# Attention weights of the fourth head turned by DMA transposes in a graph-attention layer

**Profile.** One profiled execution on the slowest core, in us unless ns is written; L12 is line 12 of the kernel. 1 busy time (PEld: TensorE's weight loads), 2 busy tenths in 40 slices (PEclk: granted clock), 3 DMA queues, 4 the chain that ended last, 5 costly groups with the idle time before them and its releaser, 6 DMA issues.

```text
span 441.4 us, 8608 instructions
## 1 busy us (share of the span) xinstructions
PE 427.3 (97%) x3664; PEld 361.3 (82%) x3664; DVE 381.2 (86%) x436; ACT 378.7 (86%) x311; POOL 0.7 (0%) x6
## 2 busy tenths in 40 slices
PE   8889979799999999999999999999999999999997
PEld 6544425788898989898989898989899898989896
DVE  3997489899999999898989899998999999999620
ACT  6466799899999998989898989898989999898510
POOL 0000000000000000000000000000000000000000
PEclk9999999999999999999999999999999999999999
DMA  8500749999999999999989899989998999995900
GB/s 283 219 0 3 294 136 154 276 180 217 187 223 200 233 187 217 173 228 178 223 172 215 180 221 173 227 156 237 167 214 170 205 191 193 211 192 109 208 8 14
DMA packets 209942, 80.30 MB, mean 182 GB/s; under 512 B 200800, under 2 KB 206944, under 8 KB 207216
## 3 DMA queue, kind: packets, MB, share of 16 engines
q1 hardware_dynamic: 209760, 79.74, 85.3%
q10 hardware_dynamic: 144, 0.01, 0.0%
HBM read 27.27 MB, written 2.13 MB: 67 GB/s over the span
## 4 chain that ended last, share of the span: by engine, by line
PE 81%; DVE 7%; ACT 6%; DMA 3%; SPq 1%; issue 1%; DVEq 0%
PE f_ps L327 70%; PE tp L306 6%; PE tp L294 4%; ACT e L432 2%; DMA wt<-in_x_dram 2%; DVE ht L590 2%; ACT e L424 1%; DMA adj_sb<-in_adj_dram 1%; ACT rows L448 1%; PE f_ps L270 1%; DVE e L618 1%; DVE rows L637 1%; DVE stats L535 1%; ACT ht L412 1%; SPq L198 1%; DVE e L574 1%
## 5 line engine op out<-in xcount | busy, mean ns | idle before, releaser
L327 PE MATMUL f_ps<-ht,wt 128*128 128x256 f16 x3072 | 338.3, 273 | 2.3 <-DVE ht L590 2.3
L327 PEld LDWEIGHTS f_ps<-ht,wt 128*128 128x128 f16 x3072 | 300.5, 98 | 37.4 <-DVE ht L590 2.6
L618 DVE CUSTOM_DVE_ANT_0 e<-e,adj_sb 128x2048 f32<-128x2048 f32 x64 | 146.1, 2283 | 5.3 <-ACT e L424 1.9
L432 ACT ACTIVATE e<-e,neg_max 128x2048 f32<-128x2048 f32 x64 | 127.5, 1992 | 1.1 <-DVE neg_max L618 1.1
L424 ACT ACTIVATE e<-dst_rows,src_col 128x2048 f32<-128x2048 f32 x64 | 127.5, 1993 | 0.6 <-DMA dst_rows<-dst_dram 0.6
L637 DVE SCALAR_TENSOR_TENSOR rows<-e,rows 128x2048 f16<-128x2048 f32 x48 | 110.0, 2291 | 16.9 <-ACT rows L448 16.4
L448 ACT ACTIVATE rows<-e 128x2048 f16<-128x2048 f32 x33 | 63.1, 1912 | 0.9
L440 ACT ACTIVATE wt<-tp 128x1024 f16<-128x1024 f32 x32 | 30.9, 1017 | 22.6 <-PE tp L306 22.6
L294 PE MATMUL tp<-adj_sb,rows 128*128 128x512 f16 x192 | 43.3, 379 | 6.0 <-DVE ht L590 5.2
L625 DVE SCALAR_TENSOR_TENSOR wt<-tp,wt 128x1024 f16<-128x1024 f32 x32 | 37.6, 1216 | 6.1 <-ACT wt L440 6.1
L294 PEld LDWEIGHTS tp<-adj_sb,rows 128*128 128x128 f16 x192 | 17.9, 98 | 30.0 <-DVE ht L590 8.6
(11 more groups left out here) (52 smaller groups left out, 69.1 us busy)
## 6 DMA issues: line engine op xcount, KB each, us to landing
adj_sb<-in_adj_dram SPq DMA_DIRECT2D x16, 1024.0 KB, 6.1
dst_rows<-dst_dram SPq DMA_DIRECT2D x4, 1024.0 KB, 8.0
x_out<-in_x_dram SPq DMA_DIRECT2D x16, 128.0 KB, 2.9
out_dram<-x_out SPq DMA_DIRECT2D x16, 128.0 KB, 2.5
wt<-in_x_dram SPq DMA_DIRECT2D x3, 512.0 KB, 8.1
wt<-rows SPq DMA_TRANSPOSE x96, 4.5
e<-in_L_gnn_W_dram SPq DMA_DIRECT2D x2, 512.0 KB, 5.7
rows<-in_L_gnn_a_dram SPq DMA_DIRECT2D x1, 1024.0 KB, 10.8
```

Of the source, the lines that this page charges most:

```text
L327: last = pe.matmul(f_ps[:, h, 0:D], weights(t, h)[:, w_part, c, :], ht[:, ht_part, c, h * D:(h + 1) * D], start=(c == 0 and w_part == ht_p ...
L432: nc.scalar.activation(e[:, h, :], e[:, h, :], ACT.Exp, bias=neg_max[:, h:h + 1], scale=-1.0, accum_out=row_sum[:, t % 2, h:h + 1]).then_i ...
L618: nc.vector.tensor_tensor_reduce(e[:, h, :], e[:, h, :], adj_sb[:, t % 2, :], -1.0, FLT_MAX, ALU.add, ALU.min, neg_max[:, h:h + 1]).then_i ...
```

**Timings so far.**

| what | before |
|---|---|
| median of 3 runs | 444.44 us (444.34 to 446.25) |
| profiled execution | 443.15 us, span 441.4 us |
| TensorE busy | 427.3 us (97%) |
| VectorE busy | 381.2 us (86%) |
| ScalarE busy | 378.7 us (86%) |
| transposes of head 3 on TensorE (L306) | 256, 30.6 us busy |
| DMA transposes | 96, median 4.5 us from issue to landing |
| queue of SyncE: time of its packets | 85.3% of 16 engines' span |
| granted TensorE clock | full in all slices |

**Computes.**

```python
h = jnp.maximum(_layernorm(x, axis=-1), 0.0)          # x: (2048, 256)
ht = (h @ W).reshape(N, 4, 256).transpose(1, 0, 2)
src = jnp.einsum('hnd,hd->hn', ht, a_src)
dst = jnp.einsum('hnd,hd->hn', ht, a_dst)
e = jax.nn.leaky_relu(src[:, :, None] + dst[:, None, :], 0.01) + adj[None]
att = jax.nn.softmax(e, axis=-1)                       # (4, 2048, 2048)
out = x + jnp.einsum('hij,hjd->hid', att, ht).mean(axis=0)
```

**Modification.** Head 3 takes the path of the other heads in every tile but the first: its rows are split into `rows16` and turned by two DMA transposes, issued at the start of the next tile's round. `rows16` keeps three places, and the four heads use them in turn (`slot`, `turn_count`) instead of one place for each of three heads. The transposes of head 3 on TensorE and the split from PSUM stay in tile 0 alone. The waits on semaphores are by place instead of by head.

```diff
     TILES = N // P
     KC = F // P
     HALF = TILES // 2
-    TURNED = 3
+    ROW_SLOTS = 3
     NH = HEADS * TILES
     BANK = 512
     LB = 4
...
     TURN_INC = 2 * 16
     assert HEADS == 4 and KC == 2 and D == F and N == 2048
 
+    def by_rows(t, h):
+
+        return h < HEADS - 1 or t > 0
+
+    row_heads = [(t, h) for t in range(TILES) for h in range(HEADS) if by_rows(t, h)]
+
+    def slot(t, h):
+        return row_heads.index((t, h)) % ROW_SLOTS
+
+    def turn_count(t, h):
+
+        return row_heads.index((t, h)) // ROW_SLOTS + 1
+
     ctx = ExitStack()
     with ctx:
         def sb(name, shape, dt):
...
         adj_sb = sb("adj_sb", [P, 2, N], F32)
         e = sb("e", [P, HEADS, N], F32)
         wt = sb("wt", [P, HEADS, 2, TILES, P], F16)
-        rows16 = sb("rows16", [P, TURNED, 2, N], F16)
+        rows16 = sb("rows16", [P, ROW_SLOTS, 2, N], F16)
         neg_max = sb("neg_max", [P, HEADS], F32)
         row_sum = sb("row_sum", [P, 2, HEADS], F32)
         row_inv = sb("row_inv", [P, 2, HEADS], F32)
...
         hi_of_group = sem("hi_of_group")
         lo_of_group = sem("lo_of_group")
         hi_of_rows, lo_of_rows, turned = [
-            [sem(f"{what}{h}") for h in range(TURNED)] for what in ("hi_of_rows", "lo_of_rows", "turned")]
+            [sem(f"{what}{u}") for u in range(ROW_SLOTS)] for what in ("hi_of_rows", "lo_of_rows", "turned")]
         sums_done = sem("sums_done")
         size_ready = sem("size_ready")
         size_spread = sem("size_spread")
...
 
         def group(t, half):
 
-            return TILES + 2 * t + half
+            return TILES + 2 * sum(not by_rows(s, HEADS - 1) for s in range(t)) + half
 
         def half_head(t, part, half):
             return weights(t, HEADS - 1)[:, part, HALF * half:HALF * (half + 1)].rearrange("p c i -> p (c i)")
...
             def turn(t, h):
                 wait(sp, sums_done, heads_before(t - 1, h) + 1)
                 for part, halves in enumerate((hi_of_rows, lo_of_rows)):
-                    sp.wait_ge(halves[h], t + 1)
-                    sp.dma_start_transpose(weights(t, h)[:, part], rows16[:, h, part]).then_inc(turned[h], 16)
+                    sp.wait_ge(halves[slot(t, h)], turn_count(t, h))
+                    sp.dma_start_transpose(weights(t, h)[:, part], rows16[:, slot(t, h), part]).then_inc(
+                        turned[slot(t, h)], 16)
 
             for tiles in (slice(0, 1), slice(1, LB)):
                 sp.dma_start(x_sb[:, tiles, :], x_t[:, tiles, :]).then_inc(x_batch_in[0] if tiles.start else x_first_in, 16)
...
             for h in range(HEADS):
                 sp.dma_start(dst_rows[:, h, :], dst_dram[h:h + 1, :].to_broadcast([P, N])).then_inc(dst_spread[h], 16)
             for t in range(TILES):
+                if t > 0 and by_rows(t - 1, HEADS - 1):
+                    turn(t - 1, HEADS - 1)
                 turn(t, 0)
                 if t >= 2:
                     store(t - 2)
...
                 turn(t, 2)
                 if t + 2 < TILES:
                     load_adj(t + 2)
+            if by_rows(TILES - 1, HEADS - 1):
+                turn(TILES - 1, HEADS - 1)
             store(TILES - 2)
             store(TILES - 1)
             for u in range(2):
...
                     pe.wait_ge(src_ready, 1)
                 else:
                     pe.wait_ge(acc_step, heads_before(t - 1, h) + 1)
-                if h < TURNED:
-                    pe.wait_ge(turned[h], TURN_INC * (t + 1))
+                if by_rows(t, h):
+                    pe.wait_ge(turned[slot(t, h)], TURN_INC * turn_count(t, h))
                 for c in range(TILES):
                     if t == 0 and h == 0:
                         pe.wait_ge(lo_of_group, c + 1)
-                    if h == HEADS - 1 and c % HALF == 0:
+                    if not by_rows(t, h) and c % HALF == 0:
                         pe.wait_ge(lo_of_group, group(t, c // HALF) + 1)
                     for w_part, ht_part in ((0, 0), (0, 1), (1, 0)):
                         last = pe.matmul(f_ps[:, h, 0:D], weights(t, h)[:, w_part, c, :],
...
             weighted_sum(0, 3)
             for t in range(1, TILES):
                 weighted_sum(t, 0)
-                transpose_head(t)
+                if not by_rows(t, HEADS - 1):
+                    transpose_head(t)
                 for h in range(1, HEADS):
                     weighted_sum(t, h)
 
...
                     if h == 0:
                         act.wait_ge(src_ready, 1)
                         act.wait_ge(w_split, 1)
-                elif h < TURNED:
-                    act.wait_ge(lo_of_rows[h], t)
+                elif by_rows(t - 1, h):
+                    act.wait_ge(lo_of_rows[slot(t - 1, h)], turn_count(t - 1, h))
                 else:
                     act.wait_ge(group_in_tp, group(t, 0))
                 nc.scalar.activation(e[:, h, :], dst_rows[:, h, :], ACT.Prelu,
...
 
             def hi_rows(t, h):
                 act.wait_ge(exp_done, HEADS * t + h + 1)
-                wait(act, turned[h], TURN_INC * t)
+                wait(act, turned[slot(t, h)], TURN_INC * (turn_count(t, h) - 1))
                 if t == 0 and h == 2:
                     act.wait_ge(group_in_tp, TILES)
-                nc.scalar.activation(rows16[:, h, 0], e[:, h, :], ACT.Copy, scale=W_SCALE).then_inc(hi_of_rows[h], 1)
+                nc.scalar.activation(rows16[:, slot(t, h), 0], e[:, h, :], ACT.Copy, scale=W_SCALE).then_inc(
+                    hi_of_rows[slot(t, h)], 1)
 
             act.dma_start(a_part[:, :], a.rearrange("h d o -> (h d o)").rearrange("(p q) -> p q", p=P)).then_inc(
                 a_part_in, 16)
...
             leaky(1, 0)
             exp(0, 3)
             for t in range(1, TILES):
+                if by_rows(t - 1, HEADS - 1):
+                    hi_rows(t - 1, HEADS - 1)
                 leaky(t, 1)
                 exp(t, 0)
                 if t == 1:
                     leaky(t, 2)
-                hi_head(t - 1)
+                if not by_rows(t - 1, HEADS - 1):
+                    hi_head(t - 1)
                 if t > 1:
                     leaky(t, 2)
                 exp(t, 1)
...
                 if t + 1 < TILES:
                     leaky(t + 1, 0)
                 exp(t, 3)
-            hi_head(TILES - 1)
+            if by_rows(TILES - 1, HEADS - 1):
+                hi_rows(TILES - 1, HEADS - 1)
+            else:
+                hi_head(TILES - 1)
 
         @block.vector
         def _(dve):
...
 
             def hi_rows(t, h):
                 dve.wait_ge(exp_done, HEADS * t + h + 1)
-                wait(dve, turned[h], TURN_INC * t)
-                nc.vector.tensor_scalar(rows16[:, h, 0], e[:, h, :], W_SCALE, None, ALU.mult).then_inc(
-                    hi_of_rows[h], 1)
+                wait(dve, turned[slot(t, h)], TURN_INC * (turn_count(t, h) - 1))
+                nc.vector.tensor_scalar(rows16[:, slot(t, h), 0], e[:, h, :], W_SCALE, None, ALU.mult).then_inc(
+                    hi_of_rows[slot(t, h)], 1)
 
             def lo_rows(t, h):
-                dve.wait_ge(hi_of_rows[h], t + 1)
-                nc.vector.scalar_tensor_tensor(rows16[:, h, 1], e[:, h, :], W_SCALE, rows16[:, h, 0], ALU.mult,
-                                               ALU.subtract).then_inc(lo_of_rows[h], 1)
+                u = slot(t, h)
+                dve.wait_ge(hi_of_rows[u], turn_count(t, h))
+                nc.vector.scalar_tensor_tensor(rows16[:, u, 1], e[:, h, :], W_SCALE, rows16[:, u, 0], ALU.mult,
+                                               ALU.subtract).then_inc(lo_of_rows[u], 1)
 
             def invert_sums(t):
                 u = t % 2
...
             scores(1, 0)
             invert_sums(0)
             for t in range(1, TILES):
+                if by_rows(t - 1, HEADS - 1):
+                    lo_rows(t - 1, HEADS - 1)
                 scores(t, 1)
                 hi_rows(t, 0)
                 lo_rows(t, 0)
-                lo_head(t - 1)
+                if not by_rows(t - 1, HEADS - 1):
+                    lo_head(t - 1)
                 if t > 1:
                     output(t - 2, 3)
                 scores(t, 2)
...
                 invert_sums(t)
                 output(t - 1, 2)
             output(TILES - 2, 3)
-            lo_head(TILES - 1)
+            if by_rows(TILES - 1, HEADS - 1):
+                lo_rows(TILES - 1, HEADS - 1)
+            else:
+                lo_head(TILES - 1)
             for h in range(HEADS):
                 output(TILES - 1, h)
 
```

**Forecast.** The prediction took the DMA to bound the changed kernel: about 23.2 us a tile against 22.7 us, so 15 x 0.5, about 8 us more than before, giving 452 us with a range of 430 to 468 us.

**Outcome.** The kernel now needs 8.7% more time.

The changed kernel takes 483.36 us (481.1 to 485.72, 4 runs) against 444.68 us before (444.34 to 446.25, 4 runs): 38.7 us more, a ratio of 1.087 (95% interval 1.081 to 1.093). Executions of a kernel can fall into a slower state, and the ratios leave such runs out, which concerns two of the four runs of one experiment.

What follows compares the result with a forecast made beforehand.

Steps and rivals of the forecast that it cites:

- TensorE is relieved of 1.75 us a tile, and the compute engines would set 21.5 us a tile.: In 15 of 16 tiles: head 3's transposes leave TensorE; compute engines alone settle near 21.5 us, about 18 us less in all.
- A transpose costs 2.45 us, from the 214 GB/s of full slices.: On the DMA: each 0.52 MB transpose takes 2.45 us at the 214 GB/s seen where only transposes run.
- The 1.05 MB of `adj` go at about 400 GB/s, 2.6 us.: In each tile's DMA: part of 1.31 MB of traffic besides transposes, put at about 400 GB/s, 3.3 us.
- Eight transposes and the other traffic make 22.9 us a tile, and with some holes 23.2 us, 0.5 us over the old tile.: DMA sum per tile: 22.9 us fills the old period, holes make 23.2 us; over 15 tiles about 8 us more.
- Places for rows and the order of the heads are loose enough.: Three slots for split rows and the order of the heads: expected to add nothing to the DMA's loss.
- The strongest way to the other side: DMA engines not limited to 214 GB/s; ScalarE and VectorE set 21.5 us a tile, about 427 us; chance of faster 0.28.

**Why the prediction was wrong.**

Slower was forecast and came, for the cause that was named, but of another size: 38.7 us more instead of 8, and 483.36 us lies outside the range of 430 to 468 us around 452 us. The main cause is DMA throughput: eight transposes and 1.31 MB of other traffic a tile are more than the DMA carries in the old tile's 22.7 us, and the tile became 26.2 us long. The kernel before with two transposes that nothing uses added in each of 15 tiles, head 3 still on TensorE, took 487.57 us; the changed kernel without 14 loads of `adj` took 441.1 us.

- **TensorE is relieved of 1.75 us a tile, and the compute engines would set 21.5 us a tile.** The transposes did go. Nothing of it was seen in the time, since TensorE then waited 50.2 us for turned weights and ScalarE 57.8 us for places to split into. The 21.5 us were never reached; without the loads of `adj` a tile took 22.5 us, with ScalarE busy for 95% of it.
- **A transpose costs 2.45 us, from the 214 GB/s of full slices.** This term was too small. Without the loads of `adj` the kernel issued 89 transposes in 250 us, 2.81 us each with the seams between them, the pauses and the small transfers on them: 8 x 2.81 = 22.5 us, where the sum had 19.6 us for transposes and about 0.65 us for the small transfers.
- **The 1.05 MB of `adj` go at about 400 GB/s, 2.6 us.** This term was somewhat too small. Leaving out 14 loads gave back 42.3 us, 3.0 us each. With the loads on ScalarE's queue the kernel took 1.071 of the time before, against 1.087 with all on SyncE's, some 7 us less: the one queue's order is a minor part, and transposes and loads do not add up their rates.
- **Eight transposes and the other traffic make 22.9 us a tile, and with some holes 23.2 us, 0.5 us over the old tile.** This is the step that failed: the tile's sum on the DMA was some 3 us too small, mostly in the price of a transpose. The two measured prices make 22.5 + 3.0 = 25.5 us; from 150 to 400 us of the changed kernel 77 transposes make 26.0 us a tile; and the loads of `adj` for tiles 3 to 15 were issued 26.2 us apart, 22.5 us before. These twelve tiles are 44.0 us longer, and 3.9 us came back in the last two, which load no `adj`. The prediction had read the stretches of a strip of the kernel before in which the DMA moved next to nothing, about 4 us of 23, as room. Part of them was not: transposes in flight stand still there too, for 1.2 us beside a fetch of instructions. The plain mean of before would have been a warning: at 197 GB/s 5.51 MB take 28.0 us. Filled, the DMA gave 212 GB/s, or 26.0 us, and no kernel here with its loads passed 215.
- **Places for rows and the order of the heads are loose enough.** True: with six places for turned weights and four for rows the kernel took 484.54 us. The chain that ended last (47% on the sums) and the waits of SyncE's queue (54.0 us for TensorE) said otherwise, and were wrong as to the cause.
- **The strongest way to the other side: 214 GB/s is a pace of handing over, the queue keeps up, 427 us.** The time did not come about. The number itself is no fixed limit of the DMA engines, as behind a pause the transposes ran at about 290 GB/s; whether the handing over or the engines set the pace stays open.

The Trainium skill's page "DMA: Bandwidth & Descriptors", section "Issuing engines are not separate DMA queues", says that DMAs from several engines end up on the same 16 DMA engines and that issuing from more engines saves only issue time. This case agrees: 210 GB/s over both queues in a run with `adj` on ScalarE's, 212 GB/s in the same stretch with all on SyncE's.

**What to carry to other kernels.**

Before work is moved from a compute engine to the DMA, divide a stage's bytes by its time, and hold that against the best mean that the same mix of transfers keeps up over several tiles. A run with transfers added that nothing needs can give that mean; here it was 212 GB/s with two more transposes a tile. At 197 of some 212 GB/s, 7% were left, and the change asked for 24% more bytes. Empty slices in a strip are not room until something is known to fill them. A chain that alternates between an engine and its queue can blame a place that was free long ago: give it more places, or add the same traffic with nobody waiting, before believing it.

**What the runs showed of the hardware.**

- DMA transposes of 0.524 MB ran at about 215 GB/s in slices full of them, with some 290 GB/s for about two microseconds after a pause; over 250 us nearly without other traffic 89 of them make 187 GB/s. What holds them to 215, the handing out of descriptors or the DMA engines, stays open. The Trainium skill's page "Advanced Engine Details and Errata", section "X-Bar Transpose (TRN2)", has "TRN2 transpose DMAs are as fast as regular DMAs" and expects 350 to 400 GB/s; the traces here differ, and they decide.
- In the changed kernel 15 of the 17 fetches of 16 KB of instructions between 110 and 400 us stand beside a stop of the transposes of 1.0 to 1.5 us; the other two fell while a load of `adj` ran. The kernel before shows such a stop, 240 to 247 us in 40 slices:

```profile
DMA  9399796811799990000006999999999999999999
GB/s 702 140 655 374 328 562 234 281 47 57 167 306 202 129 16 0 1 7 9 10 9 135 291 282 298 285 287 298 282 280 281 276 257 241 222 217 215 219 215 219
...
q8 instruction: 1, 0.02, 0.8%
```

  The seven slices of 0 to 16 GB/s are 1.2 us, and rates of 276 to 298 GB/s follow for some 1.8 us. That the fetch is the cause was not isolated.
- A load of 1.05 MB issued from another queue did not run beside the transposes for free: with the loads of `adj` on ScalarE's queue they landed after 7.7 us in the median, not 6.4 us as in the same stretch of the changed kernel, and stores of 128 KB landed after 6.8 us, not 2.5 us.
